# Issuing the second attention unit's eight stack loads behind the guard rows' fill in an attention and expert kernel on Trainium2

**Profile.** One profiled execution on the slowest core, in us unless ns is written; L12 is line 12 of the kernel. 1 busy time (PEld: TensorE's weight loads), 2 busy tenths in 40 slices (PEclk: granted clock), 3 DMA queues, 4 the chain that ended last, 5 costly groups with the idle time before them and its releaser, 6 DMA issues.

```text
span 820.4 us, 16215 instructions
## 1 busy us (share of the span) xinstructions
PE 779.3 (95%) x6153; PEld 568.7 (69%) x6153; DVE 509.0 (62%) x1118; ACT 541.0 (66%) x700; POOL 240.7 (29%) x200
## 2 busy tenths in 40 slices
PE   7998849999999999999999999999999999999993
PEld 6886524444444444444889989889899998999992
DVE  4666426667666666765877788976634545554543
ACT  5666449999999999998455555544444455555442
POOL 6224310000020022036243545252532333223332
PEclk9999959999999999999999999999999999999997
DMA  8899975667797799891681211110475433444300
GB/s 238 231 287 279 216 173 93 93 120 120 118 179 129 122 156 177 136 174 20 119 285 59 66 65 54 53 45 34 145 264 198 161 123 140 168 176 165 141 27 29
DMA packets 57929, 114.41 MB, mean 139 GB/s; under 512 B 8019, under 2 KB 35064, under 8 KB 55544
## 3 DMA queue, kind: packets, MB, share of 16 engines
q1 hardware_dynamic: 53048, 100.60, 52.4%
q0 software_dynamic: 4800, 12.73, 4.4%
HBM read 57.75 MB, written 32.49 MB: 110 GB/s over the span
## 4 chain that ended last, share of the span: by engine, by line
PE 84%; DVE 6%; ACT 4%; issue 4%; DMA 1%; POOLq 0%; DVEq 0%; POOL 0%; ACTq 0%
PE slots L2043 20%; PE o_ps L1176 15%; PE slots L1157 14%; PE slots L2060 11%; PE o_ps L2060 10%; PE slots L708 6%; PE o_ps L670 2%; PE slots L1406 2%; ACT probs L1066 2%; DVE slots L1123 1%; PE slots L648 1%; PE slots L2025 1%; ACT probs L1068 1%; DVE junk L1798 1%; DVE other_row L1875 1%
## 5 line engine op out<-in xcount | busy, mean ns | idle before, releaser
L1066 ACT ACTIVATE probs<-slots 128x1024 f32<-128x1024 f32 x270 | 254.1, 1033 | 1.6
L1123 DVE TENSOR_TENSOR slots<-slots,bias_t 128x512 f32<-128x512 f32 (+1 forms) x288 | 163.6, 607 | 100.8 <-PE slots L1157 86.0
L1949 DVE TENSOR_TENSOR h_lo<-h_f,h_hi 128x512 fp32r<-128x512 f32 (+1 forms) x136 | 96.6, 712 | 107.6 <-PE o_ps L2060 70.1
L1176 PE MATMUL o_ps<-probs,v_st 128*32 128x384 f32 (+3 forms) x1920 | 155.5, 433 | 0.3 <-ACT probs L1066 0.3
L1767 ACT ACTIVATE h_f<-slots,b_cur 128x512 f32<-128x512 f32 (+1 forms) x72 | 47.9, 665 | 88.1 <-PE slots L2043 87.8
L1767 ACT ACTIVATE h_f<-slots,b_c 128x512 f32<-128x512 f32 x64 | 43.9, 687 | 67.6 <-PE slots L2043 65.6
L1771 ACT ACTIVATE h_hi<-h_f 128x512 fp32r<-128x512 f32 (+1 forms) x136 | 84.3, 620 | 4.3
L1157 PEld LDWEIGHTS slots<-q_first,k_st 50*128 50x128 f32 x480 | 38.7, 191 | 68.4 <-ACT probs L1066 37.2
L1157 PE MATMUL slots<-q_first,k_st 50*128 50x128 f32 (+3 forms) x480 | 70.0, 377 | 14.5 <-ACT probs L1068 12.5
L1176 PEld LDWEIGHTS o_ps<-probs,v_st 128*32 128x32 f32 x1920 | 46.5, 109 | 44.7 <-issue 28.0
L1157 PEld LDWEIGHTS slots<-q_second,k_st 50*128 50x128 f32 x480 | 37.5, 184 | 53.6 <-ACT probs L1066 42.2
(11 more groups left out here) (243 smaller groups left out, 1709.3 us busy)
## 6 DMA issues: line engine op xcount, KB each, us to landing
qk_d<-parts SPq DMA_DIRECT2D x32, 512.0 KB, 8.3
cur_hi<-experts_hi SPq DMA_DIRECT2D x9, 1024.0 KB, 4.8
cur_lo<-experts_lo SPq DMA_DIRECT2D x9, 1024.0 KB, 6.9
k_st<-qk_d SPq DMA_DIRECT2D x32, 256.0 KB
xs_sb<-xs_d SPq DMA_DIRECT2D x8, 528.0 KB, 4.7
x_in<-L_attn_x SPq DMA_DIRECT2D x8, 512.0 KB, 7.8
k_st<-qk_d SPq DMA_DIRECT2D x32, 128.0 KB
q_first<-qk_d SPq DMA_DIRECT2D x16, 256.0 KB
```

The lines of the kernel that those rows point to most:

```text
L1066: nc.scalar.activation(dst, src, ACT.Exp).then_inc(exped, 1)
L1123: ins = dve.tensor_tensor(tile, tile, bias_t[:, h0:h0 + 2, first:first + w], ALU.add)
L1176: ins = pe.matmul(o_ps[32 * j2:32 * j2 + 2 * D, half, q:q + w], v_st[:, g, j, j2, :], probs[:, (k + j2 // 2) % PBUFS, j2 % 2, col:col + w] ...
L1949: dve.tensor_tensor(h_lo[:, n % 3, 0:w], h_f[:, q % 2, 0:w], h_hi[:, n % 3, 0:w].bitcast(F32), ALU.subtract).then_inc(hl_ok, 1)
```

**Starting point.**

| what | us |
|---|---|
| median of 3 runs | 818.05 (817.14 to 818.75) |
| span of the profiled execution | 820.4 |
| PE busy | 779.3 |
| ACT busy | 541.0 |
| DVE busy | 509.0 |
| POOL busy | 240.7 |

**Computes.**

```python
qkv = x @ W_attn.T + b_attn
att = einsum('bhqd,bhkd->bhqk', q, k) / sqrt(16) + rel_bias      # causal, softmax over k
x = layernorm(x + (att @ v) @ W_proj.T + b_proj)
routing = expert[argmax(x @ gate_w.T)](x)                         # relu MLP, 256 -> 1024 -> 256
x = layernorm(x + routing + shared(x))
```

**Modification.** The call `first_stack(1)` moves from its place behind the stores of the last tile but one to a place behind the four DMAs that write the guard rows. It keeps its eight DMAs, their order, their shapes and their semaphore. No wait is added or removed. What follows it on SP, from the wait for the guard rows on, stays as it is.

```diff
             sp.wait_ge(guard_out, 16)
             first_stack(0)
             body(B - 1, True, False)
-            first_stack(1)
             sp.wait_ge(ready.fill, 2)
             for part in range(GUARD):
                 src = guard_fill[:, part].bitcast(F32)
@@
                 sp.dma_start(guard_d[1:B, part].rearrange("b h t -> b (h t)").rearrange("b (p n) -> p b n", p=P),
                              src.unsqueeze(1).to_broadcast([P, B - 1, P])).then_inc(ready.guard_rows, 16)
+            first_stack(1)
             sp.wait_ge(ready.guard_rows, 32 * GUARD)
             load_guard(sp, guard_d, 0, AP_UNITS, q_second, st_ld[AP_UNITS])
             sp.wait_ge(ready.decided, 1)
```

**Effect.** Faster: a run takes 0.77% less time than it did.

The changed kernel takes 812.81 us (median of 4 runs, 812.56 to 813.68) against 818.40 us for the kernel before in the same series (4 runs), a ratio of 0.9923 with a 95% interval of 0.9906 to 0.9941. The interval stays clear of 1. The gain is 5.6 us by the medians and 6.3 by the ratio, and smaller than the 8.7 us of the forecast. A second series gave 0.9901 (0.9879 to 0.9924), 8.1 us by the ratio and 8.6 by the medians. The profiled spans differ by 9.3 us, 820.4 to 811.1. So there are two things to explain: why the spans did what was worked out, and why the medians did less.

What follows compares the result with a forecast made beforehand. The prediction took DVE's wait for code behind its jump, held up by full DMA engines, as the bound. 8.2 us from the wait plus 0.5 from PE's clock, off the 818.05 us median, gave 809.3 us, range 806.5 to 813.5.

Steps and rivals of the forecast that it cites:

- DVE waits for its code, and the code for the queued loads: DVE's 11.73 us gap behind its jump is a code fetch held up by DMA engines full of queued loads.
- The fetch: Behind DVE's jump, request, packet and end take 3.5 us (2.3 to 6.0), so the wait shrinks by 8.2 us.
- The clock: PE's clock still falls to 1.2 GHz but may return sooner after PE's restart, saving 0.5 us (-0.5 to 2.3).
- The second unit's stack: Loads moved later land by about 117.5 us; PE wants them at 121.9, so cost 0.
- The third unit's: Third unit's stack, issued at 123 us, lands at 137.4; PE wants it at 139.1, 1.7 us to spare, cost 0.
- The base of the sum: The whole 8.7 us gain, worked out on the profiled 820.4 us, is taken off the median of 818.05 us.
- a late third stack: Rival: slower transfers make PE wait up to 3 us at 139 us for the third unit's stack; 810 to 812.5 us, chance 0.13.
- the fetch doesn't care for the loads: Rival: DVE's code comes late whatever q1 has queued, so DVE still goes on at 110.7 us; 818 us, chance 0.07.
- The fetch that misses the opening: Rival: DVE's code request arrives behind the moved loads, so DVE goes on at 117.8 us; 825 us, chance 0.04.

Runs made afterwards that it cites:

- the three kernels in the new order: The changed kernel without the skipped stage, with DVE's skipped code looped, or with DVE's and PE's looped: 0.9889, 0.9910, 0.9894 of the kernel before.

**Why the prediction was right, and where it was off.**

**DVE waits for its code, and the code for the queued loads: right.** Taking away the jump alone or the loads alone removes the long wait; with both left, it is there in all four profiles. What the forecast had too strong is that the code waits for all that is queued: up to 0.49 of the 1.57 MB of the stack moved behind the packet. Only the size "11.73 us" was that of one execution.

**The fetch, 3.5 us, 2.3 to 6.0: right**, 3.19 and 2.91. Of its parts the start was 0.9 (I took 1.3), the packet 0.92 (0.65), the end 1.3 (1.55).

**The clock, 0.5 us: right**, 0.65 between the first two profiles and 0.63 between the means, and for the reason given, a shorter stretch at 1.2 GHz behind the restart. The price of 0.42 us for each us was too high: it put the whole 3.6 us by which this stretch was slow down to the clock, and by the seven profiles 0.36 is the clock's and about 0.5 us of the 3.6 is there without it. That PE's stop behind the sixth score was its cause, as I implied, isn't borne out.

**The second unit's stack: right** that it has room. **The third unit's: right as what is late next.** L252 came at 124.67 where I had 123, and the scores of the unit, at 138.66 where I had 139.1, found their data. The room was about as small as I made it. Of the three kernels in the new order in which PE goes on some 2 us earlier, one profile has a wait of 1.0 us there, one of 2.9 us, and the one with DVE's short jump has none.

**The base of the sum: the step that failed.** The forecast said that the 2.3 us between the span of 820.4 and the median of 818.05 were "not of the kind that the profiler makes", and took the whole 8.7 us off the median. But a span is 1.7 us shorter than its own time, so 820.4 stood for a slow execution of the kernel, and much of what made it slow was the very wait that the sum was about, 11.73 us where four profiles have 9.6 in the mean. Taking this mean for 11.73 gives 9.6 - 3.05 + 0.63 = 7.2 us off a base of 818.40, or 811.2 us; the two ratios measured are 6.3 and 8.1 us. The start of the third unit behind PE's first score agrees: 46.3 us in the mean of four profiles before, 39.1 in the two after, 7.2 less. The rest of the difference to 812.81, 1.6 us, is about what the kernel before differs by from series to series (818.4, 821.2, 820.4, 820.3), and I can't assign it. That 812.81 still lies within 806.5 to 813.5 owes something to luck. The range had no term for a wait that varies; its upper end was made for a fetch of 6.0 us and for a late third stack, and neither came.

**The rivals.** That the fetch doesn't care for the loads is refuted by the change itself: with them out of the way the wait is 3.19 and 2.91 us. The rule of the Trainium skill behind that rival, that an engine changes queues after each packet ("DMA: Bandwidth & Descriptors", "Queues, rings and completion order"), isn't refuted: the waits of 6.3 to 11.7 us would go with a queue served in order of arrival and also with turns that are long. No run here tells these apart. A single queue of all engines' work in order of arrival is out, since load packets issued before the jump moved behind the code. The fetch that misses the opening didn't come: the packet ran 0.9 us behind the jump. That the third stack comes late was real, only not in this kernel.

**What to carry to other kernels.**

A piece of "issue" behind a jump, with an instruction packet shortly before its end and full DMA engines up to there, is likely code that waits for them; look at what else was queued when the jump was taken, and issue what isn't urgent behind it, or make the skipped code short enough that the target is already there. More than one engine can have such a wait, here DVE and PE, and the longest hides the others. When the profiled span and the median of the runs don't fit, first find out which execution was profiled: a wait read from one profile may be the one that varies.

**What the runs showed of the hardware.**

- The wait for code behind the same jump and the same queue varied from 6.26 to 11.73 us over four executions; with the queue empty it was 2.91 and 3.19. With the queue full, 19 to 122 load packets of 4 KB that were issued before the jump moved behind the code's packet.
- With a jump PE stood still for 1.0 us ahead of its first scores, also where its code was in time (0.99 us with both jumps short); without one, for 0.26 us.
- Between the end of an instruction packet and the engine's next instruction passed 1.3 to 1.6 us, on DVE and on PE.
- In the kernel with added multiplications TensorE's clock fell to 1.2 GHz over 2 us after a stop of 1.0 us had ended, with PE busy from 101 to 108 us, and was not back at 115. Over seven profiles each us at 1.2 GHz cost 0.36 us at the start of attention.
- A timed execution was 1.7 to 1.8 us longer than its span in each of the twelve profiled runs of the experiments.
